# Channel mix to attention tile by tile, and another order of the time mix on VectorE

## The edit

`LN_GROUPS` goes from two groups to one per tile, for VectorE's statistics, GpSimd's scales and ScalarE's normalisation. TensorE transposes tiles 0 to 2, runs one half of the context's value product, transposes tile 3 and runs the other half; before, both halves came ahead of all transposes. The products for the mean magnitudes go from the third tile of the last value panel to the second. On VectorE the low part of the first output weight (`O0`) moves from before the gating to after all normalisations, and the rounding of the first gate panel to after the low parts of x and of `O1`. GpSimd adds the bias before it casts that panel, once the low parts of x are done. In the time mix, for chunks 1 and 2, the mixes behind the key mixes come after the pair-0 recurrence; the last chunk's value low parts go inside the recurrence of the chunk before, ahead of its scans.

```diff
-    LN_GROUPS = [(0, 3), (3, 4)]
+    LN_GROUPS = [(0, 1), (1, 2), (2, 3), (3, 4)]
...
             layernorm_scales(0, LN_GROUPS, xa_stats, Chain(pool, xa_scales))
-            quantised(0)
 
             pool.wait_ge(bo_in, 16)
-            pool.wait_ge(xa_norm_done, TT)
+            pool.wait_ge(xa_lo_done, KT)
             for tt in range(TT):
                 g.tensor_tensor(xt[:, 1 + tt, :], xt[:, 1 + tt, :], bo[:, :], ALU.add).then_inc(bo_done, 1)
+            quantised(0)
...
                 valued = steps.k
+                if c == PRE and h == 1:
+                    tm_lows(c + 1, 1)
...
-                tm_mix(c + 1, range(SPLITS[c + 1]))
+                tm_mix(c + 1, range(KT))
                 tm_recurrence(c, 0)
+                tm_mix(c + 1, range(KT, SPLITS[c + 1]))
...
             tm_recurrence(c, 1)
-            tm_lows(c + 1, 1)
             tm_reciprocals(c, 0)
...
             v.reciprocal(mean[:, :, 1], mean[:, :, 0]).then_inc(mean_done, 1)
-            weight_low(O0)
...
-            quantise_up(0)
-            quantise_clamp(0)
+            dve.wait_ge(xa_norm_done, TT)
+            weight_low(O0)
             for k in range(KT):
                 dve.wait_ge(xa_hi_done, k + 1)
                 v.tensor_tensor(xa_lo[:, k, :], xa_pT[k], xa_hi[:, k, :].bitcast(F32),
                                 ALU.subtract).then_inc(xa_lo_done, 1)
 
             weight_low(O1)
+            quantise_up(0)
+            quantise_clamp(0)
...
-                    if n == 3 and tt == 2:
+                    if n == 3 and tt == 1:
                         pe.wait_ge(consts_done, 1)
                         pe.wait_ge(sums_done, 3)
...
-            pe.wait_ge(cv_in, 16)
-            for b in range(2):
-                if b:
-
-                    pe.wait_ge(mean_done, 1)
-                context(1, b)
-
             pe.wait_ge(relu_done, IT)
             pe.wait_ge(x1_done, 2)
-            for a, b in LN_GROUPS:
-                xa_transposes(a, b)
+            xa_transposes(0, 3)
+            pe.wait_ge(cv_in, 16)
+            context(1, 0)
+            xa_transposes(3, TT)
+
+            pe.wait_ge(mean_done, 1)
+            context(1, 1)
```

## The program it belongs to

```python
# 1. RWKV attention on layernorm(x)
h = rmsnorm(x, ln1_w); sh = shift(h)
xk, xv, xr = (h * mix + sh * (1 - mix) for mix in (mix_k, mix_v, mix_r))
k, v, r = xk @ W_key, xv @ W_value, sigmoid(xr @ W_recept)
wkv: a, b = ew * a + exp(k) * v, ew * b + exp(k)     # over the tokens
     out = (a + exp(u + k) * v) / (b + exp(u + k) + 1e-8)
x = x + r * wkv @ W_out
h = rmsnorm(x, ln2_w); sh = shift(h)                 # channel mix
k2 = square(relu(xk @ W_key2)); r2 = sigmoid(xr @ W_recept2)
x = x + r2 * (k2 @ W_value2)
# 2. cross-attention, 16 heads of 64, 128 keys
out = softmax(q k^T * scale) v @ Wo + bo,  q = layernorm(x) @ Wq
# 3. MLP with ternary weights and 8-bit activations
down(silu(gate(x)) * up(x)),  weights rounded to -1, 0, 1 by their mean magnitude
```

## Where the time went without the edit

| | |
|---|---|
| median of 3 runs | 434.52 us (434.14 to 436.93) |
| profiled execution | 434.59 us, span 432.6 us |
| TensorE busy | 385.7 us (89%) |
| VectorE busy | 318.6 us (74%) |
| ScalarE busy | 243.7 us (56%) |
| GpSimd busy | 125.5 us (29%) |
| DMA | 53.49 MB, mean 124 GB/s |
| chain that ended last | PE 44%, DVE 18%, POOL 13%, ACT 10%, issue 9%, DMA 4% |

### One profiled run, no edit

One profiled execution on the slowest core, in us unless ns is written; L12 is line 12 of the kernel. 1 busy time (PEld: TensorE's weight loads), 2 busy tenths in 40 slices (PEclk: granted clock), 3 DMA queues, 4 the chain that ended last, 5 costly groups with the idle time before them and its releaser, 6 DMA issues.

```text
span 432.6 us, 5296 instructions; the slowest of 8 cores (425.4 to 432.6 us)
## 1 busy us (share of the span) xinstructions
PE 385.7 (89%) x1868; PEld 285.5 (66%) x1874; DVE 318.6 (74%) x553; ACT 243.7 (56%) x456; POOL 125.5 (29%) x142
## 2 busy tenths in 40 slices
PE   0389998999979999899999999978997789999995
PEld 0367886889969646678888878836784347744542
DVE  4698997986999995894939165475698882768662
ACT  1867986667733413956535075235665982536661
POOL 2153035040112225000040000056498871523110
PEclk9988998999998889998999989999998888999999
DMA  7776180603000850744560998321436562000001
GB/s 184 259 194 176 40 237 25 194 2 97 2 1 0 247 193 0 212 158 142 159 228 12 298 309 297 107 96 58 138 98 198 190 199 93 2 0 2 24 24 48
DMA packets 26728, 53.49 MB, mean 124 GB/s; under 512 B 1232, under 2 KB 1616, under 8 KB 26704
## 3 DMA queue, kind: packets, MB, share of 16 engines
q1 hardware_dynamic: 26704, 53.18, 40.2%
HBM read 52.12 MB, written 1.05 MB: 123 GB/s over the span
## 4 chain that ended last, share of the span: by engine, by line
PE 44%; DVE 18%; POOL 13%; ACT 10%; issue 9%; DMA 4%; SPq 0%; POOLq 0%; DVEq 0%; ACTq 0%
PE ps L1791 7%; PE ps L1721 5%; POOL xa_E L685 5%; PE ps L1905 4%; PE ps L1600 4%; PE ps L1595 3%; PE ps L1596 3%; DVE tm_mx L1084 3%; DMA raw<-in_w_down 3%; PE ps L1645 3%; PE ps L1849 3%; PE ps L1766 3%; PE ps L1725 2%; PE ps L1632 2%; POOL ff_wu L670 2%
## 5 line engine op out<-in xcount | busy, mean ns | idle before, releaser
L1595 PE MATMUL ps<-tm_x_hi,w_hi 128*128 128x512 f32 (+2 forms) x160 | 58.0, 375 | 6.8 <-ACT tm_x_hi L781 4.9
L1596 PE MATMUL ps<-tm_x_hi,w_lo 128*128 128x512 f32 (+2 forms) x160 | 56.7, 366 | 0.0
L1074 DVE TENSOR_TENSOR w_lo<-raw,w_hi 128x2048 fp32r<-128x2048 f32 x15 | 34.6, 2305 | 10.7 <-ACT w_hi L730 10.7
L1600 PE MATMUL ps<-tm_x_lo,w_hi 128*128 128x512 f32 (+2 forms) x160 | 39.6, 370 | 2.6 <-DVE tm_x_lo L1091 2.6
L1595 PEld LDWEIGHTS ps<-tm_x_hi,w_hi 128*128 128x128 f32 x160 | 31.9, 199 | 13.4 <-issue 5.7
L730 ACT ACTIVATE w_hi<-raw 128x2048 fp32r<-128x2048 f32 x15 | 28.6, 1916 | 14.8 <-DMA raw<-in_w_recept 5.5
L1596 PEld LDWEIGHTS ps<-tm_x_hi,w_lo 128*128 128x128 f32 x160 | 32.1, 201 | 4.4
L1600 PEld LDWEIGHTS ps<-tm_x_lo,w_hi 128*128 128x128 f32 x160 | 29.0, 203 | 8.1 <-DVE tm_x_lo L1091 3.1
L806 ACT ACTIVATE raw<-raw 128x2048 f32<-128x2048 f32 x12 | 23.0, 1915 | 15.0 <-DMA raw<-in_w_down 15.0
L1084 DVE SCALAR_TENSOR_TENSOR tm_mx<-tm_hT,rest,tm_mx 128x512 f32<-128x512 f32 (+2 forms) x47 | 27.1, 630 | 4.2 <-ACT tm_mx L766 4.2
L685 POOL TENSOR_TENSOR xa_E<-xa_E,sm 128x512 f32<-128x512 f32 x16 | 25.1, 1579 | 13.9 <-DVE sm L1407 13.9
(11 more groups left out here) (229 smaller groups left out, 989.0 us busy)
## 6 DMA issues: line engine op xcount, KB each, us to landing
raw<-in_w_gate SPq DMA_DIRECT2D x8, 1024.0 KB, 7.4
raw<-in_w_up SPq DMA_DIRECT2D x8, 1024.0 KB, 6.5
raw<-in_w_down SPq DMA_DIRECT2D x8, 1024.0 KB, 7.4
raw<-in_w_key SPq DMA_DIRECT2D x5, 1024.0 KB, 8.8
raw<-in_w_value SPq DMA_DIRECT2D x5, 1024.0 KB, 10.2
tm_xi<-in_x SPq DMA_DIRECT2D x2, 1024.0 KB, 12.0
raw<-in_w_q SPq DMA_DIRECT2D x2, 1024.0 KB, 8.2
raw<-in_w_o SPq DMA_DIRECT2D x2, 1024.0 KB, 6.9
```

The costliest lines, as they stand in the source:

```text
L1074: v.tensor_tensor(w_lo[n % RING][:, :, :], raw[home[i]][:, :, :], w_hi[n % RING][:, :, :].bitcast(F32), ALU.subtract).then_inc(lo_done, 1)
L1595: mm(out[:, 0:N[c]], w_hi[i][:, k, cols], xh[k], start=k == 0, stop=False)
L1596: mm(out[:, 0:N[c]], w_lo[i][:, k, cols], xh[k], start=False, stop=False)
L1600: ins = mm(out[:, 0:N[c]], w_hi[i][:, k, cols], xl[k], start=False, stop=k == KT - 1)
```

## A guess before measuring

The prediction took TensorE and VectorE as alternating limits in the time mix, VectorE at the last chunk's low parts, and the last tile's path before attention. Terms -2.1, -0.3 and -1.7 sum to -4.1 from 434.5: 430.4; likeliest 430.6, range 427.3 to 433.6 us.

## Measured

The kernel now needs 0.9% less time.

The changed kernel took 429.86 us (median of 11 runs, 428.65 to 432.72) against 434.08 us, a ratio of 0.991 with a 95% interval of 0.988 to 0.994. Run again later, in the last of the experiments, it took 427.51 us against 434.74 us, 0.985 (0.981 to 0.988). Times are medians of all runs, while ratios leave out the slow runs, in which cores of one die were granted a lower clock, so a ratio can differ a little from the quotient of the two times.

What follows compares the result with a forecast made beforehand.

Steps and rivals of the forecast that it cites:

- the three terms: Time mix chunk 1, -2.1 us; last chunk's value low parts, -0.3 us; channel mix to attention, -1.7 us.
- The value mixes: Time mix, chunk 1: four value mixes moved behind the recurrence remove TensorE's 1.95 us wait, perhaps the low clock; -2.1 us.
- The take-back: Time mix: the next low parts, still bound by a weight's high part, take back some gain; included in -2.1 us.
- The early low parts: Last time-mix chunk: TensorE's 2.59 us wait goes, but VectorE stays busy and TensorE waits for projections' outputs; -0.3 us.
- The step to the attention: Channel mix to attention: statistics and normalisation by tile start queries near 291.3 instead of 293.04; -1.7 us.
- the split of the context product: Before the queries: first context half, 2.77 us, follows tile 2's transposes; the other half stands behind the last transposes.
- The way to a slower kernel: Context products on the path, TensorE idle then slower-clocked, late panel load, time-mix gain swallowed by VectorE: 436.0 us.
- The other fear: Attention: the later first quantised gate panel delays its buffer's next load; part of the 436.0 us case, not sized separately.

## Afterwards

### Why the predicted time was right, and two of its terms were not

**The main cause.** The change gains in two places. Four value mixes no longer stand ahead of the recurrence for which TensorE waited: that edit alone gave 432.8 us against 435.1 (0.992). And tile-by-tile statistics, with VectorE freed of a weight's low part and of a panel's rounding, bring the queries sooner: that part alone gave 431.0 against 435.1 (0.991). The third part, the value low parts inside a recurrence, gave 1.000. The product, 0.984, is what the whole change measured in a later comparison (0.985, 427.5 us); in its first comparison it measured 0.991 (429.86 us).

**How much of the agreement is luck.** The forecast was 430.6 us as likeliest, from 427.3 to 433.6, for a gain of 4.1 us. The first comparison came within 0.7 us of it, with a gain of 4.2 us. But two of the three terms were too small, by 0.8 to 1.7 us and by 1.4 us, and the later comparison gained 7.2 us and stands at the range's lower edge. The closer agreement of the first goes with a lower clock that some cores of the changed kernel were granted there, which no term of the forecast held.

**The value mixes: mechanism right, gain mis-sized.** The prediction gave -2.1 us: a wait of 1.95 us gone in one chunk, perhaps the low clock behind it, and something taken back by the next low parts, which are bound by a weight's high part. Measured, the stretch from the first to the last transposes of the time mix fell from 91.0 to 88.1 us, -2.9, also on the cores that had kept the full clock behind the wait. The first chunk's wait gave 2.2 us of it on core 0. The other 0.6 us came one chunk later, where the same edit removes a second wait of 0.39 us (core 0) for the recurrence; the forecast had left that chunk out. Cores that ran at the lower clock behind the wait had taken 91.9 us, so there the gain is 3.8. The take-back did not come. Counted from the time mix's first transposes, the weight's high part started at 55.8 us instead of 57.8 on core 4. GpSimd's scales ahead of it were done 0.4 us sooner, and its three normalisations took 3.21 us instead of 4.82, as VectorE ran other operations beside them. I had taken that date as fixed. No run holds the date still, so what a later weight would have cost is not shown.

**The early low parts: mechanism right, and the size close.** The prediction said that TensorE's 2.6 us wait would go and that VectorE, busy 30.7 of 31 us there and with the same work, would still set the end: -0.3 us. With this edit alone the kernel took 435.3 us against 434.9 (1.000, 0.998 to 1.003). TensorE waits 2.48 us for the value bank instead of 2.59 us for the low parts, and the channel mix's transposes come 61.9 us behind the time mix's with or without it.

**The step to the attention: mechanism half right, gain mis-sized.** The prediction gave -1.7 us, from 12.1 us between the last value product and the first query to about 10.4. Measured alone: 9.0 us on seven of eight cores and 10.6 on one, so -3.1 us on full-clock cores. The 1.4 us that it missed lie in three places of the path. It put tile 2's transposes 2.9 us behind the last value product, and they came after 2.4. It took 2.77 us for the first context half, half the duration of a group of twelve products, and the half took 2.57 us from its start to that of the next work. It took 3.3 us from the last tile's transposes to the first query, and the trace of core 4 has 2.6. What it read wrongly is the split of the context product, which it took as part of the gain. With both halves ahead of the transposes again, the stretch was 8.5 us on every core and the kernel took 427.8 us, against 427.5 us for the whole change in its later comparison, so the split gave it nothing. Of the parts that remain, one is priced: with the panel's rounding put back early the stretch was 9.9 us, so its delay is worth 0.9 us. How the other 2.2 us divide between statistics by tile and the later low part of a weight no run shows.

**The way to a slower kernel.** The prediction feared an idle TensorE with a lower clock behind it. That is real: behind a wait of 2.05 us the first context half took 2.57 us on core 4 and 4.27 us on core 2, where neighbouring products were 0.85 us apart instead of 0.43, half the speed for most of it, that is 1.2 GHz in place of 2.4. Four of the eight cores of that profile showed it (10.6 us from the last value product to the first query, against 9.0), and no core of the changed kernel's second profile did. The Trainium skill, TensorE: Matmul & The Clock Gate, Part 1, says that the throttled clock is the default state and that activity releases it, with 1.2 GHz for the idle state and 2.4 GHz for the busy one; these rows agree with the two speeds. The other fear, the panel cast later and its buffer's next load late, did not show: from the first query to the output products the kernels with the late cast took 60.2 to 60.4 us in the experiments, and the profile of before has 60.1 us.

**What was not forecast.** From the channel mix's transposes to its first key the changed kernel took 9.1 us instead of 7.4. This is not the change's: with the step to the attention alone, where the program is that of before up to there, it was 8.9 us. The low parts alone gave 8.7 us, and the mixes alone 7.4 in the median, with 9.0 or 9.1 on three cores. What differs is where the lower clock fell. In the profile of before it fell on the time mix's output products (core 1 from 145 to 163 us: 0.86), and TensorE reached the next transposes late and waited at most 0.6 us for them. With the step alone the same products ran at 1.00, TensorE was done early, waited 3.08 us on core 1, and the transposes behind that ran at the lower clock (0.66 from 165 to 170 us, 1.00 in before). The channel mix's transposes came 62.1 and 61.9 us after the time mix's all the same.

Against that, the channel mix took 104.2 us in the profile of before and 101.2 to 102.3 us in all other kernels, one with nothing changed up to there but the free low parts: the granted clock on cores 4 to 7 of before was 0.95 from 176 to 276 us and is 0.99 or 1.00 on those cores of the changed kernel. That share of the two profiles' difference is not the change's.

**Why the first comparison gave 0.991 and the later one 0.985.** The profiles show where the time went. In the first, cores 2 and 3 of the changed kernel had a granted clock of 0.81 from 69 to 77 us, where no wait stands ahead of it, and 0.97 over the channel mix; in the later one all eight cores had 1.00 in both. Core 2, the slowest in eight of the eleven runs of the first comparison, took 89.8, 103.3 and 10.7 us for the time mix, the channel mix and the step to the queries; the later medians are 88.1, 101.7 and 9.0 us. Why those cores were granted less, and why the kernel before did not suffer as much beside them, stays open.

### What to carry to other kernels

Before freeing the engine that waits, find the one that has no gap behind the wait: if it is busy 30.7 of 31 us with the same work afterwards, the wait only changes its name. When an edit stands in a loop, price every pass of it: here the second chunk gave 0.6 us that the forecast had left out. Keep other work, on the same engines or beside them, away from a small chain of statistics, scales and normalisation between two matmul stages: here one panel's rounding beside it cost the chain 1.8 us and the step 0.9. And in this kernel filler work for TensorE was better left in one piece ahead of that chain (8.5 us) than split around it (9.0 or 10.6).

### What the runs showed of the hardware

GpSimd's times depend on what VectorE does beside it: three normalisations of 128x512 in 4.82 or 3.21 us, one of them in 0.77 to 2.33 us; a 128x1 addition in 0.19 or 1.16 us and a 128x1 operation on the scales in 0.55 or 1.41 us while VectorE rounds a 128x2048 panel. The addition that took 1.16 us began at 276.91 and ended at 278.07, and VectorE's rounding beside it ended at 278.02: the small operation lasted as long as the large one. The Trainium skill, GPSIMD Engine Reference, section Specifications, has GpSimd share its SBUF interfaces with VectorE, with contention from VectorE instructions in a two-port mode or with two inputs in SBUF. The contention shows in these rows; the panel's rounding has one tile as input, and in which mode it ran no row shows.

Behind a wait of about 2 us the lower clock followed on some cores and not on others in the same run. Before a projection of the kernel before, six cores waited 1.92 to 1.95 us: over the 8 us from 69 to 77 two of them were granted 0.79 (products 0.43 us apart instead of 0.23) and four 1.00. Before the transposes of the changed kernel all waited about 2.05 us, and on four of eight cores part of what followed ran at half speed (core 2: products 0.85 us apart instead of 0.43).

A granted clock below 1.00 also came without a wait. On core 2 of the changed kernel, in its first comparison, TensorE was busy throughout and its products were 0.26 us apart instead of 0.23 (columns as in the tables of busy time):

```profile
69.00:77.00 8.00, 8.00 (x32) 6.67 (x31) 6.69 (x8) 7.45 (x11) 0.53 (x1) 0.81 0.03 3
```

Over the channel mix (176 to 276 us) about a hundred products on each of cores 4 to 7 of before had that spacing, some 55 on cores 2 and 3, and none on cores 0 and 1; in the later profile of the changed kernel no core had any.
